# Patch convolutions and query products in one stage, on image rows split by parity

**Profiler page.** One profiled execution on the slowest core, in us unless ns is written; L12 is line 12 of the kernel. 1 busy time (PEld: TensorE's weight loads), 2 busy tenths in 40 slices (PEclk: granted clock), 3 DMA queues, 4 the chain that ended last, 5 costly groups with the idle time before them and its releaser, 6 DMA issues. The chain is left out here.

```text
span 7997.2 us, 123173 instructions
## 1 busy us (share of the span) xinstructions
PE 6916.9 (86%) x38274; PEld 3725.9 (47%) x38274; DVE 5842.8 (73%) x5708; ACT 4018.5 (50%) x6797; POOL 3606.3 (45%) x2432
## 2 busy tenths in 40 slices
PE   8959479999987369787999999999899999999970
PEld 7845223333335224574222222222277777777760
DVE  4630468777742258213999999999899999999975
ACT  4410456666641357202666666666555555555532
POOL 0100012222210300002777777777688888888860
PEclk9979789999988689756999999999899999999985
DMA  2252443333335623532000000000000000000016
GB/s 71 68 124 46 164 131 100 99 102 100 100 108 123 244 99 103 133 84 46 14 15 13 14 14 13 15 13 14 13 10 11 10 10 10 10 10 11 10 37 188
DMA packets 555088, 500.09 MB, mean 63 GB/s; under 512 B 222861, under 2 KB 462388, under 8 KB 547788
## 3 DMA queue, kind: packets, MB, share of 16 engines
q1 hardware_dynamic: 554763, 495.54, 23.0%
HBM read 328.99 MB, written 163.76 MB: 62 GB/s over the span
## 5 line engine op out<-in xcount | busy, mean ns | idle before, releaser
L2549 DVE TENSOR_TENSOR_SCAN spa_hs<-spa_p_d,spa_hs,spa_bx 128x483 f32<-128x483 f32 x1168 | 1634.5, 1676 | 0.0
L2679 POOL TENSOR_TENSOR spe_hc<-spe_hs,spe_cu 128x1024 f32<-128x1024 f32 x552 | 1291.9, 2361 | 312.5 <-DVE spe_hs L2876 312.5
L2275 POOL TENSOR_TENSOR spa_hc<-spa_hs,spa_cr 128x966 f32<-128x966 f32 x592 | 1223.9, 2068 | 427.7 <-DVE spa_hs L2549 411.6
L2876 DVE TENSOR_TENSOR_SCAN spe_hs<-spe_p_d,spe_bx 128x1024 f32<-128x1024 f32 x552 | 1232.8, 2275 | 46.6 <-ACT spe_p_d L2825 45.9
L2753 PE MATMUL spe_p_y<-spe_idt,spe_hc 128*128 128x128 f32 x8832 | 1036.1, 276 | 0.0
L2753 PEld LDWEIGHTS spe_p_y<-spe_idt,spe_hc 128*128 128x128 f32 x8832 | 1013.9, 193 | 0.0
L1070 DVE TENSOR_REDUCE attention_nm<-attention_p_s 128x2 f32<-128x640 f32 x1024 | 789.2, 812 | 259.2 <-PE attention_p_s L927 258.1
L2535 DVE TENSOR_TENSOR spa_bx<-spa_br,spa_p_u 128x952 f32<-128x952 f32 x592 | 938.2, 1585 | 33.7 <-PE spa_p_u L2345 33.7
L1028 ACT ACTIVATE attention_pr<-attention_p_t 128x512 f32<-128x512 f32 x1280 | 710.6, 598 | 411.7 <-PE attention_p_t L950 285.8
L2825 ACT ACTIVATE spe_p_d<-spe_p_d 128x896 f32<-128x896 f32 x552 | 474.1, 900 | 869.8 <-PE spe_p_d L2738 869.4
L2460 ACT ACTIVATE spa_p_d<-spa_p_d,spa_av 128x483 f32<-128x483 f32 x1184 | 705.1, 634 | 409.8 <-PE spa_p_d L2332 407.7
(11 more groups left out here) (423 smaller groups left out, 10807.0 us busy)
## 6 DMA issues: line engine op xcount, KB each, us to landing
attention_qs<-scratch_qp SPq DMA_DIRECT2D x768, 64.0 KB, 2.6
attention_rc<-scratch_den SPq DMA_DIRECT2D x128, 256.0 KB
scratch_qp<-queries_parts SPq DMA_DIRECT2D x96, 256.0 KB, 2.5
spa_xt<-scratch_x SPq DMA_DIRECT2D x148, 121.5 KB, 2.6
front_xs<-in_x_dram SPq DMA_DIRECT2D x64, 256.0 KB, 2.9
scratch_xf<-front_out SPq DMA_DIRECT2D x64, 256.0 KB, 2.3
queries_xs<-scratch_xf SPq DMA_DIRECT2D x32, 512.0 KB, 4.5
attention_xs<-in_x_dram SPq DMA_DIRECT2D x128, 128.0 KB, 4.2
```

Source lines behind the costliest of these rows:

```text
L2275: nc.gpsimd.tensor_tensor(hc[:, k % 8:k % 8 + 2, :], hs[:, k:k + 2, :], cr2[:, s % 2, :].unsqueeze(1).broadcast_to([128, 2, NA]), ALU.mult ...
L2549: nc.vector.tensor_tensor_scan(hs[:, k, v], p_d[k % 4][:, v], bx[:, k, v], 0.0 if start else hs[:, k, NA - 1:NA], ALU.mult, ALU.add).then_ ...
L2679: nc.gpsimd.tensor_tensor(hc[:, k, :, d, :].rearrange("p s d t -> p d s t"), hs[:, k % 2, d, :, :], rows, ALU.mult)\
L2876: nc.vector.tensor_tensor_scan(hs[:, k % 2, d].rearrange("p d s t -> p (d s t)"), p_d[h][:, :], bx[:, k % 2, d].rearrange("p d s t -> p (d ...
```

**Old kernel.**

- time, median of 3: 7990.96 us
- profiled execution: its own time: 7999.3 us
- profiled execution: span of its trace: 7997.2 us
- PE busy over the span: 6916.9 us (86%)
- VectorE busy (DVE): 5842.8 us (73%)
- ScalarE busy (ACT): 4018.5 us (50%)
- mean DMA rate: 63 GB/s

**Reference program.**

```python
xf = x + x_gated                                   # (b, c, h, w)
x_flat = xf.reshape(b, c, n).transpose(0, 2, 1)
q = (x_flat @ q_w + q_b).reshape(b, n, NUM_HEADS, D).transpose(0, 2, 1, 3)
...
xs = _conv(xf, sr_w, stride) + sr_b[None, :, None, None]   # 8x8 patches stride 8, 16x16 patches stride 16
...
attn = jax.nn.softmax(jnp.einsum('bhqd,bhkd->bhqk', q, k) * scale, axis=-1)
out = jnp.einsum('bhqk,bhkd->bhqd', attn, v)
...
return out.transpose(0, 2, 1).reshape(b, c, h, w) + x
```

**Modification.**

`xf` is laid out by parity of the row: `(2, C, B, H/2, W)`. Partitions now hold the 64 channels of even rows and those of odd rows, for all four images. One product thus takes two taps that lie one row apart; its output is 64 channels wide, and the two pairs of images go to the two 64-column strips, each with a product of its own. The zero products and the zeroed weight blocks are gone. The query products are made in the same stage from the same tile in SBUF, before the convolutions in TensorE's program order, with both loops written out; `query_parts` and its second load of `xf` are gone. The query parts and the attention's chunks are ordered by parity too: a chunk is four rows of one parity, so the attention's load of `x` and store of `x1` go in pieces of 512 B rather than 2 KB. The front stage stores each unit in two DMAs rather than one, its table of row frequencies permuted to suit.

```diff
--- before.py
+++ after.py
...
+    ov = xf.rearrange("q c b i w -> q i b c w")
     STEPS = NU + LAG + 2
...
+                    b, c = divmod(G4 * v, C)
+                    for q in range(2):
+                        sp.dma_start(ov[q, :, b, c:c + G4, :], out[KH * q:KH * q + KH, v % 2]).then_inc(stored[v % 2], 16)
             for s in range(2):
-                sp.wait_ge(stored[s], 16 * (NU // 2))
+                sp.wait_ge(stored[s], 32 * (NU // 2))
 
         @block.gpsimd
         def _(pool):
...
+                    dve.wait_ge(stored[v % 2], 32 * (v // 2))
                 nc.vector.tensor_copy(out[:, v % 2], p_img[:, :, :]).then_inc(img_copied, 1)
...
-def query_parts(nc, xf, wq, bq, qp):
...
+def patches_and_queries(nc, xf, w1, w2, bias, wq, bq, xs, qp):
+    HALF, QC, NQ, NX = HW // 2, 1024, B * HW // 2048, 8
+    PIECE = B * HALF // NX
+    xv = xf.rearrange("q c b i w -> (q c) (b i w)")
+    qv = qp.rearrange("k b q c n -> k (q c) b n")
+    with Stage(nc, "patch") as st:
+        xr = st.sb("x", [128, B * HALF])
+        wb = st.sb("wb", [128, 3, 32, C])
+        bs = st.sb("bs", [128, 2])
+        res = st.sb("res", [128, 2, NK])
+        bq_ = st.sb("bq", [128, 1])
+        qf = st.sb("qf", [128, 2, QC])
+        rest = st.sb("rest", [128, 2, QC])
+        parts = st.sb("parts", [128, 2, 3, QC], BF16)
+        p_q = [st.ps(f"p_q{s}", [128, 2, 512]) for s in range(2)]
+        acc = [st.ps("acc1", [128, 2, NK1]), st.ps("acc2", [128, 2, NK2])]
+        consts_in, x_in, w_in = st.sem("consts_in"), [st.sem(f"x_in{i}") for i in range(NX)], [st.sem(f"w_in{i}") for i in range(3)]
+        w_used, summed, ready, xs_stored = st.sem("w_used"), st.sem("summed"), st.sem("ready"), st.sem("xs_stored")
+        q_done, q_ready, first, rested, second, third = (st.sem(n) for n in ("q_done", "q_ready", "first", "rested", "second", "third"))
+        stored = st.sem2("stored")
+        def place(u):
+            b, j = divmod(u * QC, HALF)
+            return b, slice(j, j + QC)
+            for dst, src in ((w[:, :], wq), (bq_[:, :], bq), (bs[:, :], bias)):
+                sp.dma_start(dst, src).then_inc(consts_in, 16)
+            def load_x(i):
+                sp.dma_start(xr[:, i * PIECE:(i + 1) * PIECE], xv[:, i * PIECE:(i + 1) * PIECE]).then_inc(x_in[i], 16)
+            def load_w(i):
+                if i >= 3:
+                    sp.wait_ge(w_used, i - 2)
+                src = w1 if i == 0 else w2[:, 2 * (i - 1):2 * i]
+                sp.dma_start(wb[:, i % 3], src.rearrange("p e k o -> p (e k) o")).then_inc(w_in[i % 3], 16)
+            for i in range(NX):
+                load_x(i)
+            for i in range(3):
+                load_w(i)
+            for u in range(NQ):
+                b, cols = place(u)
+                for k, done in enumerate((first, second, third)):
+                    sp.wait_ge(done, u + 1)
+                    sp.dma_start(qv[k, :, b, cols], parts[:, u % 2, k]).then_inc(stored[u % 2], 16)
+            for i in (3, 4):
+                load_w(i)
+            sp.wait_ge(ready, 2)
+            sp.dma_start(xs, res[:, :, :]).then_inc(xs_stored, 16)
+            sp.wait_ge(xs_stored, 16)
+                sp.wait_ge(stored[s], 48 * (NQ // 2))
+            def query(u):
+                if u * QC % PIECE == 0:
+                    pe.wait_ge(x_in[u * QC // PIECE], 16)
+                if u >= 2:
+                    pe.wait_ge(q_ready, u - 1)
+                for a in range(2):
+                    mm = nc.tensor.matmul(p_q[u % 2][:, a, :], w[:, :], xr[:, u * QC + 512 * a:u * QC + 512 * a + 512], start=True, stop=True)
+                mm.then_inc(q_done, 1)
+            def convolve(n, i, e0, e1, last):
+                k = (8, 16)[n]
+                xq = xr[:, :].rearrange("p (a j y e x k) -> p e k j a y x", j=2, a=2, e=k // 2, k=k, x=W // k)
+                pe.wait_ge(w_in[i % 3], 16 * (i // 3) + 16)
+                for e in range(e0, e1):
+                    for t in range(k):
+                        for j in range(2):
+                            mm = nc.tensor.matmul(acc[n][64 * j:64 * j + 64, :, :], wb[:, i % 3, (e - e0) * k + t, :], xq[:, e, t, j],
+                                                  start=(e == 0 and t == 0), stop=(last and e == e1 - 1 and t == k - 1))
+                mm.then_inc(w_used, 1)
+                if last:
+                    pe.wait_ge(w_used, i + 1)
+                    pe.sem_inc(summed, 1)
+            pe.wait_ge(consts_in, 48)
+            for u in range(NQ):
+                query(u)
+            convolve(0, 0, 0, 4, True)
+            for i in range(4):
+                convolve(1, i + 1, 2 * i, 2 * i + 2, i == 3)
+            act.wait_ge(consts_in, 48)
+            def read(u):
+                act.wait_ge(q_done, u + 1)
+                if u >= 2:
+                    act.wait_ge(rested, u - 1)
+                nc.scalar.activation(qf[:, u % 2], p_q[u % 2][:, :, :], ACT.Identity, bias=bq_[:, 0:1]).then_inc(q_ready, 1)
+                if u >= 2:
+                    act.wait_ge(stored[u % 2], 48 * (u // 2))
+                act.wait_ge(q_ready, u + 1)
+                nc.scalar.activation(parts[:, u % 2, 0], qf[:, u % 2], ACT.Copy).then_inc(first, 1)
+            def middle(u):
+                act.wait_ge(rested, u + 1)
+                nc.scalar.activation(parts[:, u % 2, 1], rest[:, u % 2], ACT.Copy).then_inc(second, 1)
+            for u in range(NQ + 1):
+                if u < NQ:
+                    read(u)
+                if u >= 1:
+                    middle(u - 1)
+            for n, (a, b) in enumerate(((0, NK1), (NK1, NK))):
+                act.wait_ge(summed, n + 1)
+                nc.scalar.activation(res[:, :, a:b], acc[n][:, :, :], ACT.Identity, bias=bs[:, n:n + 1]).then_inc(ready, 1)
+            for u in range(NQ + 1):
+                if u < NQ:
+                    s = u % 2
+                    dve.wait_ge(first, u + 1)
+                    if u >= 2:
+                        dve.wait_ge(third, u - 1)
+                    nc.vector.tensor_tensor(rest[:, s], qf[:, s], parts[:, s, 0], ALU.subtract).then_inc(rested, 1)
+                if u >= 1:
+                    s = (u - 1) % 2
+                    dve.wait_ge(second, u)
+                    nc.vector.tensor_tensor(parts[:, s, 2], rest[:, s], parts[:, s, 1], ALU.subtract).then_inc(third, 1)
...
+                self.m2, self.i0 = self.k // 2, self.k // 2 * 4
...
+                self.m2, self.i0 = r * 2 + (later * 2 + u // 2), r * 8 + (later * 8 + u // 2 * 4)
...
-            self.cols = bass.ds(self.k * QC, QC)
+            self.q = u % 2
+            self.cols = bass.ds(self.m2 * QC, QC)
+            self.rows = bass.ds(self.i0, 4)
...
-        xv = x.rearrange("b c h w -> b c (h w)")
-        ov = x1.rearrange("b c h w -> b c (h w)")
+        xv = x.rearrange("b c (i q) w -> b q c i w", q=2)
+        ov = x1.rearrange("b c (i q) w -> b q c i w", q=2)
...
-                    src = qp[k, c.b].rearrange("(h d) n -> d h n", h=NH)[:, :, c.cols]
+                    src = qp[k, c.b, c.q].rearrange("(h d) n -> d h n", h=NH)[:, :, c.cols]
...
-                sp.dma_start(xs[:, c.u, :], xv[c.b][:, c.cols]).then_inc(x_in[c.u], 16)
+                sp.dma_start(xs[:, c.u, :].rearrange("c (i w) -> c i w", w=W), xv[c.b, c.q][:, c.rows, :]).then_inc(x_in[c.u], 16)
...
-                sp.dma_start(ov[c.b][:, c.cols], out[:, c.u, :]).then_inc(out_stored[c.u], 16)
+                dst = ov[c.b, c.q][:, c.rows, :] if isinstance(c.i0, int) else ov[c.b, c.q][:, 2:, :][:, bass.ds(c.i0 - 2, 4), :]
+                sp.dma_start(dst, out[:, c.u, :].rearrange("c (i w) -> c i w", w=W)).then_inc(out_stored[c.u], 16)
...
-    k["sr1"], k["sr2"] = p("sr1_w").transpose(1, 2, 3, 0), p("sr2_w").transpose(1, 2, 3, 0)
+    for n, q in ((1, 8), (2, 16)):
+        k[f"sr{n}"] = p(f"sr{n}_w").transpose(1, 2, 3, 0).reshape(C, q // 2, 2, q, C).transpose(2, 0, 1, 3, 4).reshape(128, q // 2, q, C)
...
-    k["c_k"] = np.stack([co[kk], si[kk]], 1)
+    hh = np.arange(H).reshape(H // 2, 2).T.reshape(H)
+    k["c_k"] = np.stack([co[kk][:, hh], si[kk][:, hh]], 1)
...
-    "xf": (B, C, H, W), "xs": (128, 2, 320),
-    "kd": (B, 99, 1280, BF16), "vd": (B, 128, VC), "den": (4, NH, 512), "qp": (3, B, C, HW, BF16), "x1": (B, C, H, W), "st1": (B, C, 32, 6),
+    "xf": (2, C, B, H // 2, W), "xs": (128, 2, 320),
+    "kd": (B, 99, 1280, BF16), "vd": (B, 128, VC), "den": (4, NH, 512), "qp": (3, B, 2, C, HW // 2, BF16), "x1": (B, C, H, W), "st1": (B, C, 32, 6),
...
-    patch_convolutions(nc, *of("xf sr1 sr2 srb xs"))
+    patches_and_queries(nc, *of("xf sr1 sr2 srb wq bq xs qp"))
...
-    query_parts(nc, *of("xf wq bq qp"))
...
```

More of the change, by code:

```diff
@@ L84, in gated_frequencies @@
     xv = x.rearrange("b c h w -> h (b c) w")
-    ov = xf.rearrange("b c h w -> h (b c) w")
+    ov = xf.rearrange("q c b i w -> q i b c w")
     STEPS = NU + LAG + 2
@@ L151, in _ @@
                     sp.wait_ge(img_copied, v + 1)
```

(41 more changed lines are left out.)

**Forecast.** Where the change acts, load, convolutions, keys and values, and queries were taken to follow one another. Convolutions -117, queries +31, weights +16 gave -70; barrier -2, attention +8: net -64, so 7927 us, 8 in 10 between 7870 and 8045.

**Effect.** The edit saved 1.2% of the run time.

The changed kernel takes 7893.85 us (median of 4 runs, 7891.22 to 7902.44), the kernel before 7988.51 us (4 runs beside them, 7985.69 to 7993.15): 0.9883 of the time before, with a 95% interval of 0.9866 to 0.9900. The spans of the two profiled executions are 7997.2 and 7900.3 us, a difference of 96.9 us.

The account below looks back on a forecast made before the run.

Parts of the forecast that it names:

- The convolutions: Convolution stretches, keys and values included: 60 + 58 = 118 us, 117 saved, if the two 64-column strips run together.
- The rival: Convolutions: both strips share a read path that limits strided reads; they stay at 235 us, kernel about 8045; chance of slower 0.24.
- ScalarE's splitting of the queries: Query loop: first stores stand behind eight image pieces and three weight blocks, so the third tile waits until about 98 us.
- the image's time: Image load ahead of the queries: the weight load issued just behind it landed after 81.3 us, loads landing in order.
- a tile: Query loop with two output buffers: near 6.5 us per tile; thirty tiles at 6 to 6.5 make about 190 us.
- landing: Last term of a query tile's time: 2.5 us for the store to land, with about 0.5 of issue.
- 47 lost were forecast: Load and queries: some 31 us more than the old query stage, plus 16 for weights now landing ahead.
- One barrier less: Barriers between stages: one fewer, saving 2 us.
- The attention: Attention stage: more and shorter packets cost 8 us, by estimate.

**Why the prediction was right about the direction, and which steps failed.**

The main cause of the measured outcome: ahead of the attention the changed kernel is 160 us faster. Of these, 118 lie in the convolutions, and 113 of them come from the products for the two pairs of images running at the same time in the two 64-column strips of TensorE. With both in one strip the convolutions took 229 us and not 116, and the kernel took 1.0036 of the time before: more than its whole gain was gone. Another 37 us come from loading the image over 128 partitions rather than 64: with the halves put back the attention began 36.8 us later. Of the 160 us, 60 were lost again in the spectral scan stage, whose source is the same, because the code that TensorE loops over there came to lie in another place; with 16 instructions added ahead of that loop the kernel took 0.976 of the time before, and not 0.988.

- The convolutions were to fall to 118 us, 117 saved, because two strips run together: 116 us measured, 118 saved. The rival, that the reads with a stride are limited by a path that both strips share, fell: a pass of 512 such columns costs 0.92 us alone (117.7/128) and 0.46 us when two strips share the time (59.0/128).
- ScalarE's splitting of the queries was to wait at the third tile of 1024 columns until about 98 us into the fused stage: it waited until 52 us (549.17 against 497). That the first stores stand behind the image in the queue held, as their landing of 36.7 us shows. The step that failed is the image's time, taken over as 81 to 82 us from transfers that spanned 64 partitions, when the diff makes them span 128. It took about 37.
- From there a tile was to take near 6.5 us, 6 to 6.5 in all: 5.53 us as a rule, 162.7 us for 29 tiles, 5.6 each. The chain was the one described, ScalarE waiting for the store of the tile two before: copy 1.06, remainder 1.23, third part 1.22 and landing 2.0 make 5.5. Its last term was mis-sized, the landing being 2.0 us and not 2.5 with 0.5 of issue. The queue was less busy than in the stage before (DMA share 0.37 against 0.74), which may be why; no run isolated it. Also, TensorE is two tiles ahead and began to convolve at 702 us, 10 us before the last copy. Together load and queries cost 206 us and not the 290 implied: 37 us saved, where 47 lost were forecast.
- One barrier less was to save 2 us: what is left ahead of the attention, beside the convolutions, load and queries, is 5 us saved.
- The attention was to lose 8 us to more and shorter packets: it took 9.4 us more in the two traces, 1279.9 against 1270.5. With 16 instructions added ahead of the spectral loop it was 1279.1 in the changed kernel and 1271.2 in the kernel before, so the loss comes with the change. That the shorter pieces cause it was only argued; no run isolated it.
- Not in the sum at all: the spectral stage's +60. The sum had assumed that a stage whose source doesn't change keeps its time. By a count of the two programs the loop's code moved by 1040 TensorE instructions, and a turn of the loop then took 119.2 us and not 114.5.

The forecast of 64 us saved fell 31 short of the medians' 95. That it came so near is luck in good part, two misses of opposite sign: 84 us too much for load and queries, 60 too little for the spectral stage.

Left open: why the loop's code is fetched in 9 transfers a turn where a count gives 8 blocks; why TensorE loses more to the lower clock behind two stops in the changed kernel (119.2 us a turn) than behind two of like length in the kernel before with 16 instructions added (117.8); and the stretch between attention and spatial scan. It took 1369.7 us in the kernel before and 1363.8 in the changed one, but 1355.7 in the kernel before with the 16 instructions, which come after it, and 1380.8 with the image loaded in halves, which comes ahead of it. So 5.9 us there can't be told from scatter.

**What to carry to other kernels.**

Split small outputs over TensorE's column strips even where the moving data are read with a stride: here the passes overlapped in full. Let a large load span all 128 partitions, and when a change alters a transfer's shape, don't carry over its old rate. When a change moves code, compare every later stage that loops over many TensorE instructions (here 1647): if the profile lists instruction transfers in each turn, a few instructions added ahead of the loop may keep its code resident. Here that was worth as much as the change itself, 98 us against 95, and in the kernel before the same 16 instructions cost 32 us, so it has to be measured.

**What the runs showed of the hardware.**

- The place of a loop's code alone moves a stage of about 2000 us by 5%: 16 TensorE instructions ahead of the loop brought it from 2071.8 to 1968.4 us in one kernel and from 2012.0 to 2054.1 in the other. Two further kernels with the loop where the changed kernel has it took 2076.5 and 2076.9 us. The code fetched is little (1.77 MB in 1374 us); what costs are the stops behind the jump, 1.3 to 1.9 us at the loop's head and 2.2 to 2.9 a few instructions on, and the lower clock after them.
- Two passes of float32 products with 128 x 64 weights, in different strips, keep their 1.1 us each and finish in the time of one, with moving data 32 bytes apart.
- The image (16.8 MB) moved from memory at 429 GB/s over 128 partitions and at 208 over 64, with one queue and the same 16 KB runs.
- Fusing two stages was worth nothing for load and queries by itself: with the image in transfers of 64 partitions, load and queries together end at 740 us, 244 after the image's first transfer, as long as the 243 us that the two stages took apart. By a count, what fusing gains (two tiles made during the load, TensorE two tiles ahead at the end) is paid back by tiles 5.5 us apart rather than 5.0 (159 us over 32) and by the wait until the queue has passed the image.
